# A graph layer with relations: the self loop moved into the link matrix, row gathers, edge columns and a broadcast moved in their engines' orders

### What is the reference?

```python
h = maximum(layernorm(x), 0)
seg = edge_type * n + dst
agg = segment_sum(h[src], seg, 34 * n)
cnt = segment_sum(1, seg, 34 * n)
mean = agg / maximum(cnt, 1)
h1 = einsum('rni,rio->no', mean, W_rel) + h @ W_root + b_rgcn
xw = h1 @ W_gcn
deg = segment_sum(1, dst, n) + 1
dinv = rsqrt(deg)
out = segment_sum(xw[src] * (dinv[src] * dinv[dst])[:, None], dst, n)
out = out + xw * (dinv * dinv)[:, None]     # the self loop
return x + out + b_gcn
```

### What was edited?

- sums_start is gone. The self loop comes in as an identity added to the block of the link matrix; x and the bias are added in result, ahead of which VectorE now waits for them.
- The gathers of h for tiles 2 and 3 stand ahead of GpSimd's wait for the stored inverse counts, and SyncE issues that store, not ScalarE.
- In VectorE's turn the one-hots of the edge columns come after the same-target matrix, the diagonal and the row numbers. TensorE uses them in the next tile, between the halves of its product.
- TensorE broadcasts the target numbers of a later tile ahead of the product, not between its halves.

```diff
+        s_diff = sem("links_counted")
-        s_self = sem("start_sums_ready")
...
@@ sync @@
+            sp.wait_ge(s_inv, 1)
+            for lo, hi in PARTS:
+                sp.dma_start(inv_dram.rearrange("(b d r) o -> d b (r o)", b=NB, r=R)[lo:hi, :, :],
+                              inv[lo:hi, :, :]).then_inc(s_invst, 16)
             with sp.Fori(1, R) as r:
                 load_relation(r)
...
@@ gpsimd, pair @@
                     t = 2 * j + u
-                    pool.wait_ge(s_T, t + 1)
-                    gather_h(t + 2, u)
                     if t >= 2:
+                        pool.wait_ge(s_T, t + 1)
+                        gather_h(t + 2, u)
                         pool.wait_ge(s_evac, t - 1)
...
             add_root(HELD)
             add_root(HELD + 1)
+            for u in range(2):
+                pool.wait_ge(s_T, u + 1)
+                gather_h(u + 2, u)
             pool.wait_ge(s_invst, 32)
...
@@ scalar @@
             tile_hi(0, 0)
-            act.wait_ge(s_inv, 1)
-            for lo, hi in PARTS:
-                act.dma_start(inv_dram.rearrange("(b d r) o -> d b (r o)", b=NB, r=R)[lo:hi, :, :],
-                              inv[lo:hi, :, :]).then_inc(s_invst, 16)
             act.wait_ge(s_deg, 1)
...
@@ vector, pair @@
                     rows_together(2 * j + (u + 2), u, j + 2)
+                    same_dst(2 * j + (u + 2), u, psT[1][:, BANK:BANK + P])
+                    diagonal(2 * j + (u + 3), 1 - u)
+                    sum_rows(2 * j + u, u, j)
                     if columns[0]:
                         for i in range(2):
                             n = 4 * j + (2 * u + i)
                             if not (first_pair(j) and u == 0):
                                 dve.wait_ge(s_tab2, n - 1)
                             dst_onehots(n, 8 * j + (4 * u + 2 * i), i)
-                    same_dst(2 * j + (u + 2), u, psT[1][:, BANK:BANK + P])
-                    diagonal(2 * j + (u + 3), 1 - u)
-                    sum_rows(2 * j + u, u, j)
...
-            def sums_start(b):
-                dve.wait_ge(s_xw, b + 1)
-                V.scalar_tensor_tensor(x_kept[:, b, :], acc[:, slot_of(b), :], dinv[:, b:b + 1], x_kept[:, b, :],
-                                       ALU.mult, ALU.add).then_inc(s_self, 1)
...
@@ vector, node_links @@
-                last.then_inc(s_links, 1)
+                last.then_inc(s_diff, 1)
+                dve.wait_ge(s_diff, b + 1)
+                V.tensor_tensor(links[:, b, :], links[:, b, :], ident[0:ND, 0:ND], ALU.add).then_inc(s_links, 1)
...
@@ vector, the blocks of the gcn @@
-                if b == 1:
-                    dve.wait_ge(s_xb, 16 * NB)
-                if b:
-                    sums_start(b - 1)
                 if b + 1 < NB:
                     gcn_lo(b + 1)
...
-            dve.wait_ge(s_self, NB - 1)
-            for b in range(NB - 1):
+            for b in range(NB):
                 xw_rest(b)
-            sums_start(NB - 1)
-            dve.wait_ge(s_self, NB)
-            xw_rest(NB - 1)
+            dve.wait_ge(s_xb, 16 * NB)
             for b in range(NB):
                 result(b)
...
@@ tensor, tile_product @@
-            def tile_product(t, u, first_grain):
+            def tile_product(t, u, first_grain, moves):
...
+                broadcast_dst(t + 2, u, psT[1][:, BANK:BANK + P])
                 for h in range(2):
...
-                    if h == 0:
-                        broadcast_dst(t + 2, u, psT[1][:, BANK:BANK + P])
+                    if h == 0 and moves:
+                        for i in range(2):
+                            dst_move(*moves[i])
...
@@ tensor, pair @@
-                    tile_product(2 * j + u, u, 4 * j + (2 * u - 4 * SORT_PAIRS))
-                    if columns[0]:
-                        for i in range(2):
-                            dst_move(4 * j + (2 * u + i), i, first_pair(j) and u == 0 and i == 0)
+                    moves = ()
+                    if columns[0] and not (first_pair(j) and u == 0):
+                        moves = [(4 * j + (2 * u + i - 2), i, first_pair(j) and i == 0) for i in range(2)]
+                    tile_product(2 * j + u, u, 4 * j + (2 * u - 4 * SORT_PAIRS), moves)
...
             def columns_done():
                 columns[0] = False
+                for i in range(2):
+                    dst_move(4 * SORT_PAIRS - 2 + i, i, False)
```

### What did one profiled run look like?

How to read it: one execution, slowest core, us unless ns; L and a number is a source line. 1 busy time by engine, 2 the same in 40 slices (tenths; PEclk the granted TensorE clock), 3 DMA queues, 4 the chain that set the end, 5 groups by cost and what they waited for, 6 DMA issues and landing times.

```text
span 1686.4 us, 33557 instructions
## 1 busy us (share of the span) xinstructions
PE 1477.6 (88%) x9030; PEld 1376.0 (82%) x9031; DVE 1053.6 (62%) x2494; ACT 585.7 (35%) x753; POOL 793.7 (47%) x577
## 2 busy tenths in 40 slices
PE   0798869999999999999999999999999993348898
PEld 0467659999998999999999999999999991348898
DVE  9999847667676776777767755555655552023632
ACT  7468422323223234433344334224224221012310
POOL 0211345656566556565665667767766760310000
PEclk9999989999999999999999999999999995769999
DMA  7521257777667777778777887788888873730011
GB/s 215 160 46 37 66 171 208 189 193 188 177 180 216 211 189 194 190 200 230 203 196 186 224 228 206 225 228 217 231 228 213 228 171 83 154 57 1 19 37 37
DMA packets 94278, 279.53 MB, mean 166 GB/s; under 512 B 19604, under 2 KB 21515, under 8 KB 94235
## 3 DMA queue, kind: packets, MB, share of 16 engines
q0 software_dynamic: 54336, 169.83, 43.2%
q1 hardware_dynamic: 37080, 105.17, 19.1%
q10 hardware_dynamic: 2819, 4.01, 0.8%
HBM read 212.97 MB, written 69.79 MB: 168 GB/s over the span
## 4 chain that ended last, share of the span: by engine, by line
PE 43%; DVE 21%; DMA 15%; issue 11%; POOL 5%; DVEq 2%; ACT 1%; POOLq 0%; ACTq 0%
DMA node_sums<-y_out,sum_row 12%; PE psY L1379 8%; PE psY L1381 7%; PE psY L1380 7%; PE psT L1366 6%; DVE w_ring L824 4%; PE psY L1486 2%; PE psY L1489 2%; PE psY L1487 2%; DVE h_gathered L1081 2%; PE psT L1396 2%; POOL invbuf L491 1%; PE psY L1308 1%; DVE oh_hi L990 1%; DVE oh_c L998 1%
## 5 line engine op out<-in xcount | busy, mean ns | idle before, releaser
L1379 PE MATMUL psY<-w_ring,a_hi 128*128 x1632 | 575.6, 353 | 0.0
L1381 PE MATMUL psY<-w_ring,a_lo 128*128 x1632 | 548.1, 336 | 0.0
L1380 PE MATMUL psY<-w_ring,a_hi 128*128 x1632 | 547.2, 335 | 0.0
L496 POOL DMA_INDIRECT node_sums<-y_out,sum_row x136 | 239.9, 1764 | 191.8 <-DVE sum_row L1100 106.6
L1379 PEld LDWEIGHTS psY<-w_ring,a_hi 128*128 128x128 f32 x1632 | 309.5, 190 | 1.9
L1380 PEld LDWEIGHTS psY<-w_ring,a_hi 128*128 128x128 f32 x1632 | 307.9, 189 | 0.0
L1381 PEld LDWEIGHTS psY<-w_ring,a_lo 128*128 128x128 f32 x1632 | 306.7, 188 | 0.0
L684 ACT ACTIVATE y_out<-psY,invbuf 128x768 f32<-128x768 f32 x136 | 122.8, 903 | 454.7 <-PE psY L1381 281.8
L483 POOL DMA_INDIRECT h_gathered<-h_rows,idx_src x138 | 170.7, 1237 | 179.9 <-PE psT L1366 140.3
L1116 DVE TENSOR_TENSOR a_lo<-psT,a_hi 128x768 fp32r<-128x768 f32 x137 | 131.0, 956 | 169.2 <-ACT a_hi L668 162.9
L1366 PE MATMUL psT<-same_dst,h_gathered 128*128 128x128 f32 x1644 | 212.4, 280 | 19.8 <-DVE same_dst L1086 14.8
(11 more groups left out here) (245 smaller groups left out, 1878.8 us busy)
## 6 DMA issues: line engine op xcount, KB each, us to landing
w_raw<-in_L_gnn_W_rel_dram SPq DMA_DIRECT2D x34, 2304.0 KB
node_sums<-in_L_gnn_b_rgcn_dram SPq DMA_DIRECT2D x1, 3750.0 KB
x_nodes<-in_x_dram SPq DMA_DIRECT2D x5, 672.0 KB
h_rows<-h_gathered ACTq DMA_DIRECT2D x10, 336.0 KB
x_kept<-in_x_dram SPq DMA_DIRECT2D x1, 3360.0 KB
out_dram<-x_kept SPq DMA_DIRECT2D x10, 336.0 KB
acc<-node_sums SPq DMA_DIRECT2D x4, 672.0 KB
w_root<-in_L_gnn_W_root_dram SPq DMA_DIRECT2D x1, 2304.0 KB, 8.4
```

What stands on the lines that cost most here:

```text
L496: nc.gpsimd.indirect_dma_start(sum_dram, bass.IndirectOffsetOnAxis(sum_row[u][:, 0:1], 0), ysb[u][:, :], None, compute_op=ALU.add).then_in ...
L1379: mm(o, ahi[u][:, c, :], part[0][:, c, cols], start=(c == 0), stop=False)
L1380: mm(o, ahi[u][:, c, :], part[1][:, c, cols], start=False, stop=False)
L1381: last = mm(o, alo[u][:, c, :], part[0][:, c, cols], start=False, stop=(c == KC - 1))
```

### How long did it take before?

| | before |
|---|---|
| median of 3 runs | 1694.87 us (1693.49 to 1695.98) |
| profiled execution | 1688.22 us |
| its span in the profile | 1686.4 us |
| TensorE matmul (PE) busy | 1477.6 us, 88% |
| TensorE weight load (PEld) busy | 1376.0 us, 82% |
| VectorE (DVE) busy | 1053.6 us, 62% |
| ScalarE (ACT) busy | 585.7 us, 35% |
| GpSimd (POOL) busy | 793.7 us, 47% |

### What did the forecast say?

The largest term was TensorE idling at the end while VectorE waited for the last bias row. Terms 47 + 4 - 1 + 9 + 11 = 70 us off 1694.9 gave 1625 us, range 1612 to 1640.

### Faster or slower?

Faster: a run takes 5.3% less time than it did.

The changed kernel takes 1605.18 us (median of 4, 1602.59 to 1606.53); the kernel before took 1695.19 us beside it. The ratio is 0.9468 (95% interval 0.9452 to 0.9485): 90 us less. The span of the profiled execution is 1604.7 us, against 1686.4 us.

A forecast was written before the change was run, and what follows sets the result against it.

The forecast's parts named there:

- the order of the loop with edge columns: Loop making edge columns: columns come a tile ahead of their use, cutting TensorE's excess idle time of 13.7 us; 11 us off.
- the wait for x and the bias at the end: End of kernel: VectorE's wait for the last bias row before the first sum into x_kept goes, hidden until block 0's result; 47 us off.
- The ten sums into x_kept out of VectorE's turn: End of kernel: ten sums of 1.02 us leave the turn, most of each covered by a ScalarE copy; 4 us off.
- ten identities in: End of kernel: ten identity additions come in, two of them before the first link product; 1 us back.
- The early gathers of the third and fourth tiles' rows: Start: third tile's gather no longer waits for the inverse counts' store; ScalarE's wait for weights holds some back; 9 us off.
- The way to end slower, the broadcast or the columns stalling every product: Tile products: each stalls on VectorE, 0.6 us in each of 136 tiles, 82 us, giving 1707 us; chance of slower 0.01.

### Why was the prediction wrong in its size?

The forecast was 1625 us, in 1612 to 1640; measured were 1605.18 us. The direction and the places of the gains were right. One term, the order of the loop with edge columns, was forecast at half of what it gave or less, and that carried the result out of the range: the terms added to 70 us, the traces differ by 81.7 us, and 11 of the 11.7 us between lie in that loop. Most of the other 8 us up to the 90 of the medians is the quick execution that the forecast's rows came from.

- **Main cause of the gain: the wait for x and the bias at the end, forecast 47 us off, right and slightly too small.** Before, VectorE stood 53.88 us ahead of its first sum into x_kept until the last bias row had landed, while the high part of block 2 was ready 48.7 us before its low part was made (1446.49 against 1495.21). After, the stage between the low parts of blocks 0 and 2 took 17.1 us and not 66.3. With nothing but that wait put back into the changed kernel it took 1657.75 us, and VectorE waited 54.13 us again. That is 49 us in the traces and 51 by the ratios, more than half of the 90. Part of the difference is the next step: with the wait back, blocks 2 to 3 took 11.35 us at a granted clock of 0.67, without it 8.67 us at 1.00, 2.7 us more that the wait costs. The bias rows still land late; nothing asks for them until 1505 us, when the first result is made, and the last of them was issued at 1450.58. The Trainium skill, "PSUM — Partial Sum Buffer", section "Engine vs sequencer instructions", says that the queues of ScalarE, VectorE and GpSimd are strictly first in, first out; the trace agrees: the low part started 0.94 us after the sum ahead of it, not when its own operand was there.
- **The ten sums into x_kept out of VectorE's turn, 4 us off, and ten identities in, 1 us back: too much, and near the number by luck.** Blocks 2 to 9 took 4.0 us less, as if by the sums; but 2.7 of these are the slow step behind the wait, which came back with the wait alone and without any sum. From the low part of block 2 to the end the kernel with only the wait put back took 189.8 us, and the kernel before 191.2 and 190.7 us in two profiles: sums and identities together gave about 1 us, not 3.
- **The early gathers of the third and fourth tiles' rows, 9 us off, too much.** The first was issued 11.7 us earlier, but its rows were summed only 4.1 us earlier, after 10.12 us of waiting for them; counted from the first rows that are summed, 5.2 us. The forecast took most of the earlier issue for an earlier arrival. With the store of the inverse counts and the gathers put back alone, the time was 1610.69 us, 4.4 us more, and the third tile's output came 5.7 us later, counted in the same way; another 2.2 us at the start are the loop's order.
- **The new order in the loop with edge columns (their one-hots made last in VectorE's turn and used by TensorE a tile later), 11 us off: this step failed.** With the loop's order put back alone the kernel took 1635.94 us, 31 us more, and 26 us more in the tiles with columns of its trace; the traces of before and after differ by 22.0 us there. The forecast read 5.49 us of idle time in 100, took off the idle rate of the later plain loop (1.6 in 100) as if it had to remain, and then took 11 of the 13.7 us that were left. Nothing remained: TensorE was busy 100.00 us of 100. And idle time was not the whole loss, because the clock was below full too. In the 300 us from 260 to 560 TensorE idled 14.0 us but did 1872 matmuls where 2003 fit, which is 19.6 us; the granted clock was 0.99 there and 1.00 after. Over the 350 us of the stretch, 350 x (1 - 1872/2003) is 23 us. The row that the forecast used had both parts: 5.49 us of idle time and a clock of 0.98, which is 2 us in 100, give an estimate of 26 us over 350. Its count of matmuls, 611 in 100 us, would not have helped then: the plain loop, with other work in its tiles, has 618.
- **The measure of before.** The profile that the forecast read came from an execution of 1688.22 us, quicker than those timed. A second profile, of 1695.04 us, has 355.0 us for tiles 2 to 40 where the first has 349.5. The loss that the order took away varies between executions; the traces show 22 to 27 us of it, the medians 31.
- **The way to end slower, the broadcast or the columns stalling every product: not seen.** TensorE waited 0.4 us in all for columns in the stretch, and no wait for a diagonal is listed.

Why the order of the loop works: it takes both of its halves. With the columns made last on VectorE but used at once by TensorE, the kernel took 1664.11 us (TensorE waits 29.5 us for columns); with the columns made first but used a tile later, 1644.16 us (TensorE waits 23.9 us for the same-target matrix). With neither half it took 1635.94 us: the first half alone is clearly slower than that, the second not faster (the intervals overlap). Both had the broadcast ahead of the product, for which no wait of TensorE is listed; the 31 us hold that move too, and it was not tried alone. What TensorE needs next, the matrix of the coming merge, has to leave VectorE before what it needs a tile later, and the columns have to be needed a tile later for that order to be free.

The parts put back one at a time cost 51, 31 and 4 us, 86 of the 90; the sums themselves were not put back alone, and the traces give about 1 us for them with the identities. The rest is within the intervals.

### What carries over to other kernels?

Look in each in-order engine for an instruction that waits for late data while work behind it is ready: an operand that only the last stage needs belongs to the last stage. When work is to be used a tile later, move it behind the urgent work at its maker in the same step; here neither of the two moves alone made the kernel faster, and one made it 25 us slower than neither, by the ratios. And size a stall by its whole idle time and the clock lost beside it, without taking off the idle time of another stretch as if it had to remain; afterwards, check it by work done, matmuls per 100 us against a stretch of the same work without stalls.

### What was not expected of the hardware?

- Waits on TensorE cost more than their length here. In 300 us with 24.2 us of idle time the mean granted clock was 0.94, and the merges' matmuls took 310 ns on average; with 0.02 us of idle time it was 1.00 and they took 276 ns. The loss was 43.9 us, 1.8 times the idle time. In the long stall at the end of the kernel before it fell to 0.52 from 1450 to 1500 us, near the lower of its two levels (1.2 of 2.4 GHz), and the step behind the stall ran at 0.67, 11.68 us long where the changed kernel took 8.67. The Trainium skill, "TensorE: Matmul & The Clock Gate", section "What's actually happening", says that the throttled state is the default and that activity releases it; the trace agrees, 0.52 with 3.00 us of work in 50 and 0.95 in the 90 us from 1500 on, with 76.98 us of work.
- A gather that is issued 11.7 us earlier may land only 4.1 us earlier, 5.2 us when a later start of the whole trace is taken off: beside it ran the load of a relation's weights, which ScalarE waited for until 229.66 us, and GpSimd waited 7.57 us at the same time for rows that it was adding to node_sums. Which of the two held the gather was not tried.
- Two profiles of the same kernel, 1688.22 and 1695.04 us, differ most in the stretch whose engines wait for each other each tile (5.5 us in 38 tiles); behind the last tile the slower one was even 1.6 us quicker (292.7 us against 294.3).
